# Cross attention with its scores eight units behind the maxima across batches, both as 64-row tiles on 128-key chunks, key-major maxima, and a ring of three single banks

## The chip, the core and the metric

The kernel runs on one core of a Trainium2 chip. Its time is the device time of one launch in microseconds (us). A core has TensorE (PE in the profile, its weight loads PEld), VectorE (DVE), ScalarE (ACT), GpSimd (POOL) and SyncE (SP), which here only issues DMAs. TensorE's clock has two levels, 1.2 and 2.4 GHz; PEclk is the share of the higher one that was granted.

## What is computed

Four transformer layers are run one after the other on 32 batches of 100 tokens with 128 channels. Three of them hold a cross attention of 16 heads of 8 channels over a context of 1444 tokens (stages `cross0`, `cross1`, `cross3` below); the fourth, a single-headed one, is not touched.

```
def mha(q, k, v):
    d = C // H                                    # 128 // 16
    scores = einsum('bqhd,bkhd->bhqk', qh, kh) / sqrt(d)
    attn = softmax(scores, axis=-1)               # over 1444 keys
    return einsum('bhqk,bkhd->bqhd', attn, vh)
...
q = h @ q_w + q_b;  kv = context @ kv_w + kv_b    # cross0: context as it is
kv_c = _ln(context) @ W_kvc + b_kvc               # cross1: context layer-normed
xkv = _ada_ln(x_kv, t_vec, Wss_kv, bss_kv)        # cross3: layer-normed, then scaled and shifted by batch
```

## The kernel before, in words

`build` runs the stages in sequence. `cross_attend` is one stage: for every engine a program of 32 periods, one per batch, with the body `period(b, ...)` (L963 on TensorE and its sisters on the other engines). In period b three batches are in work: the scores, exponentials and products with the values of batch b; the maxima of batch b+1; and the preparation of batch p = b+2, whose context (and its normalisation) is loaded for b+3.

- Preparation. TensorE turns the normalised context (L949, only cross1 and cross3), ScalarE copies it out (L1083, L1086), TensorE projects keys (L961, `project_k`, three blocks of 484, 484 and 476 keys) and values (L968). A key is kept as three bf16 parts whose sum is the fp32 value: ScalarE writes part 0 (L1092), VectorE the rest (L1126), GpSimd splits the rest into parts 1 and 2 (`split_rest`, L492 and L493). Queries are split likewise by GpSimd alone (`split`, L497, L498, L492, L493).
- Packing. SP then copies the parts into the layout for the products, `q_packed` and `k_packed`: per half a of the heads six terms of eight rows (`slot_rows`), so 12 DMAs for the queries (L848) and 12 for the keys (L855), all counted by the semaphore `packed_in`. A key DMA reads 64 rows and writes 8 partitions. There are three slots of the packed tensors, but one set of parts: GpSimd (L878) and ScalarE (L1090) do not touch the parts for p before the packing of the batch before has landed, and `maxima(0)` of batch b+1 waits for the packing of b+1.
- Units. 12 chunks of 121 keys times 2 halves of the head pairs give NU = 24 units u. `scores(u)` (L1004): four matmuls of 128 rows x 121 keys x 200 columns. `maxima(u)` (L1025): two concurrent matmuls on 64-row tiles with tokens on the partitions, 2 x 482 keys. VectorE reduces these to two columns (L1178, 100 x 964), ScalarE takes the exponential of 800 columns (L1107), `values(u)` (L1038) multiplies with the values, fp32, on four 32-column tiles. Scores and maxima take turns in three slots of two PSUM banks each (`slot_of_s`, `slot_of_m`), so each waits for the other's reader.
- Shift. At the head of period b VectorE finishes the maxima of b (L1163 on), TensorE turns them (L975), VectorE copies them (L1171), and SP writes them into `q_packed` (L836); only then can `scores(0)` of b start. The projections of p are done in the same place.

The order is fixed by the program: each engine runs its own list, and semaphores join them. Two lines matter below:

```
pool.wait_ge(packed_in, at(p * NPACK))                 # before the split of the queries of p
pe.wait_ge(packed_in, at((n + 1) * NPACK))             # in maxima(0), n = b + 1
```

## Time and profile before

| | us |
|---|---|
| median of 3 runs | 7076.38 (7055.99 to 7077.07) |
| profiled execution, whole time | 7069.1 |
| its span | 7067.4 |
| TensorE, VectorE, ScalarE, GpSimd busy | 5197.8, 4330.0, 2950.5, 1524.4 |
| granted clock of TensorE, mean | 0.807 |

The span runs from the first to the last instruction. The three cross-attention stages lie at 560 to 2170 us, about 2300 to 3990 us and 5430 to 7010 us of it. An engine's busy time is an average over stages; what a period costs is read from the distance of the same instruction in consecutive periods.

### The profile page before, as it was taken

How to read it: one execution, taken by the hardware profiler on the slowest of the kernel's cores; microseconds unless marked ns; L12 is line 12 of the kernel's file. 1: busy time of each engine (PE TensorE's matmuls, PEld its weight loads, DVE VectorE, ACT ScalarE, POOL GpSimd, SP SyncE). 2: the span in 40 equal slices, each digit the busy share in tenths (PEclk: the TensorE clock that was granted, in tenths of full speed). 3: DMA queues.
4: the chain of work that ended last, by engine and by line, in shares of the span. 5: the costliest groups of instructions: out<-in, count | busy, mean ns of one | idle time of the engine just before them, and what ended most of it. 6: DMA issues, size and time to landing. Idle time of an engine off the chain costs nothing. (4 is left out here: it accounts for less than half of the span.)

```text
span 7067.4 us, 127283 instructions
## 1 busy us (share of the span) xinstructions
PE 5197.8 (74%) x42256; PEld 3061.9 (43%) x42256; DVE 4330.0 (61%) x7955; ACT 2950.5 (42%) x4202; POOL 1524.4 (22%) x1808
## 2 busy tenths in 40 slices
PE   3654889989854553888888886466685688888887
PEld 2322555555532331544544453255453355444554
DVE  2645778888822554877777783222224577777785
ACT  1221555555532120555555553233221355555554
POOL 1102111111101103333333320000001433333330
PEclk6556999999976555989999997577776799999998
DMA  1202333333300202333333330033200333333331
GB/s 29 39 9 58 72 77 77 78 74 78 62 4 2 43 16 39 74 66 68 70 68 65 69 61 4 14 101 97 69 0 1 74 67 68 71 68 72 67 69 34
DMA packets 326351, 384.51 MB, mean 54 GB/s; under 512 B 164788, under 2 KB 231860, under 8 KB 325592
## 3 DMA queue, kind: packets, MB, share of 16 engines
q1 hardware_dynamic: 301784, 306.28, 21.9%
q0 software_dynamic: 24064, 71.14, 4.3%
q8 instruction: 362, 5.93, 0.4%
q14 instruction: 141, 1.16, 0.1%
HBM read 126.14 MB, written 1.64 MB: 18 GB/s over the span
## 5 line engine op out<-in xcount | busy, mean ns | idle before, releaser
L1178 DVE TENSOR_REDUCE cross_block_max<-cross_psum 100x2 f32<-100x964 f32 x2304 | 2596.5, 1153 | 679.6 <-PE cross_psum L1025 672.0
L1107 ACT ACTIVATE cross_prob<-cross_psum 121x800 f32<-121x800 f32 (+1 forms) x2304 | 1915.1, 838 | 1387.6 <-PE cross_psum L1004 1378.5
L1004 PE MATMUL cross_psum<-cross_q_packed,cross_k_packed 128*121 128x200 bf16 (+1 forms) x9216 | 1359.2, 274 | 350.4 <-DMA cross_q_packed<-cross_shift_rows 271.5
L1004 PEld LDWEIGHTS cross_psum<-cross_q_packed,cross_k_packed 128*121 128x121 bf16 (+1 forms) x9216 | 889.1, 142 | 998.9 <-issue 548.8
L1025 PE MATMUL cross_psum<-cross_k_packed,cross_q_packed 64*100 64x482 bf16 x4608 | 1001.8, 432 | 162.8 <-ACT cross_v_and_ones L1098 45.4
L1038 PE MATMUL cross_psum<-cross_prob,cross_v_and_ones 121*32 121x200 f32 x18432 | 1032.0, 346 | 0.5 <-ACT cross_prob L1107 0.5
L1038 PEld LDWEIGHTS cross_psum<-cross_prob,cross_v_and_ones 121*32 121x32 f32 x18432 | 499.9, 111 | 344.4 <-issue 229.8
L1025 PEld LDWEIGHTS cross_psum<-cross_k_packed,cross_q_packed 64*100 64x100 bf16 x4608 | 290.4, 123 | 557.1 <-ACT cross_prob L1107 229.0
L905 POOL TENSOR_TENSOR cross_rstd<-cross_var_eps,cross_minus_half 121x12 f32<-121x12 f32 x64 | 147.1, 2298 | 1126.6 <-DVE cross_var_eps L1151 1126.6
L961 PE MATMUL cross_psum<-cross_ctx_channels,cross_w 128*128 128x484 f32 (+1 forms) x576 | 316.2, 676 | 72.0 <-DMA cross_ctx_channels<-in_ctx_t 39.9
L493 POOL TENSOR_TENSOR cross_k_part<-cross_k_rest,cross_k_part 128x484 bf16<-128x484 f32 (+1 forms) x288 | 315.6, 1096 | 52.6 <-POOL cross_k_part L492 52.6
L1092 ACT ACTIVATE cross_k_part<-cross_psum,bias_columns 128x484 bf16<-128x484 f32 (+1 forms) x288 | 186.4, 661 | 317.7 <-PE cross_psum L961 160.8
L693 ACT ACTIVATE self_prob<-self_psum 100x800 f32<-100x800 f32 x128 | 105.4, 836 | 458.4 <-PE self_psum L664 458.4
L968 PEld LDWEIGHTS cross_psum<-cross_w,cross_ctx_channels 128*121 128x121 f32 (+1 forms) x2304 | 268.3, 185 | 45.5 <-issue 45.5
L1308 PE MATMUL attend_psum<-attend_prob_turned,attend_ctx_tokens 121*128 121x100 f32 (+1 forms) x768 | 170.0, 419 | 157.0 <-DMA attend_ctx_tokens<-in_ctx_n 157.0
L1126 DVE SCALAR_TENSOR_TENSOR cross_k_rest<-cross_psum,bias_columns,cross_k_part 128x484 f32<-128x484 f32 (+1 forms) x288 | 194.4, 714 | 145.7 <-ACT cross_k_part L1092 143.5
L949 PE MATMUL cross_psum<-constants,cross_ctx_tokens 121*128 121x121 f32 (+1 forms) x768 | 119.5, 315 | 219.2 <-POOL cross_ctx_tokens L918 126.9
L497 POOL CAST cross_q_part<-q_channels 128x100 bf16 (+1 forms) x96 | 26.0, 271 | 1161.5 <-DMA cross_k_packed<-cross_k_part 1161.5
L968 PE MATMUL cross_psum<-cross_w,cross_ctx_channels 128*121 128x128 f32 (+1 forms) x2304 | 268.8, 274 | 0.0
L644 PE MATMUL self_psum<-self_k_packed,self_q_packed 128*100 128x100 bf16 x1024 | 118.5, 292 | 166.5 <-DVE self_minus_max L703 84.3
L1308 PEld LDWEIGHTS attend_psum<-attend_prob_turned,attend_ctx_tokens 121*128 121x128 f32 (+1 forms) x768 | 162.3, 325 | 162.3 <-issue 156.5
L1377 DVE COPY attn_channels<-attend_psum 128x100 f32 (+1 forms) x32 | 8.4, 261 | 328.3 <-PE attend_psum L1308 328.3
(210 smaller groups left out, 5631.5 us busy)
## 6 DMA issues: line engine op xcount, KB each, us to landing
cross_k_packed<-cross_k_part SPq DMA_DIRECT2D x1152, 180.5 KB
cross_ctx_tokens<-in_ctx_n POOLq DMA_DIRECT2D x64, 665.5 KB, 7.8
cross_ctx_channels<-in_ctx_t POOLq DMA_DIRECT2D x32, 722.0 KB, 4.6
attend_ctx_channels<-in_ctx_t SPq DMA_DIRECT2D x32, 722.0 KB, 7.6
attend_ctx_tokens<-in_ctx_n SPq DMA_DIRECT2D x32, 665.5 KB
cross_q_packed<-cross_q_part SPq DMA_DIRECT2D x1152, 12.5 KB
self_q_packed<-self_q_part SPq DMA_DIRECT2D x192, 50.0 KB
self_k_packed<-self_k_part SPq DMA_DIRECT2D x192, 50.0 KB
```

Source lines behind the costliest of these rows:

```text
L493: link(pool.tensor_tensor(parts[2], rest, parts[1], ALU.subtract))
L905: pool.tensor_tensor(rstd[:, :], ve[:, :], half[:, :], ALU.pow).then_inc(rstd_ready, 1)
L961: pe.matmul(ps[:, 2 * t + 1, 0:kn], W[:, 0:P], xt[:, k0:k0 + kn], start=True, stop=True).then_inc(k_ps, 1)
L968: mm = pe.matmul(ps[0:kn, 2 * t, (c % 4) * P:(c % 4 + 1) * P], xt[:, k0:k0 + kn], W[:, P:2 * P], start=True, stop=True)
L1004: mm = pe.matmul(flat[0:kn, base + 200 * i:base + 200 * (i + 1)], kx[r][:, pr, k0:k0 + kn], qx[r][:, pr, :], start=True, stop=True)
L1025: mm = pe.matmul(ps[0:TOK, 2 * slot_of_m(u) + a, 0:MAXK], qx[rn][rows, pr, a * TOK:(a + 1) * TOK], kx[rn][rows, pr, k0:k0 + MAXK], start=T ...
L1038: mm = pe.matmul(ps[32 * j:32 * j + 32, SUM, half_ * 2 * TOK:(half_ + 1) * 2 * TOK], v[r][0:kn, c0:c0 + 32], prob[0:kn, u % RING, j * 2 * ...
L1092: act.activation(kp[0][:, k0:k0 + kn], ps[:, 2 * t + 1, 0:kn], ACT.Identity, bias=col(bk)).then_inc(k1_ready, 1)
L1107: act.activation(prob[0:kn, u % RING, :], flat[0:kn, base:base + 2 * GT], ACT.Exp, scale=ISQ).then_inc(prob_ready, 1)
L1126: dve.scalar_tensor_tensor(krest[:, k0:k0 + kn], ps[:, 2 * t + 1, 0:kn], col(bk), kp[0][:, k0:k0 + kn], ALU.add, ALU.subtract).then_inc(re ...
L1178: dve.tensor_reduce(bmax[:, 2 * u:2 * u + 2], ps[0:TOK, 2 * slot_of_m(u):2 * slot_of_m(u) + 2, 0:MAXK], AX.X, ALU.max).then_inc(max_done, 1)
L1308: mm = pe.matmul(ps[:, 6, 0:TOK], xn[0:rows_of[c], c, :], probT[0:rows_of[c], c, :], start=(c == 0), stop=(c == CHUNKS - 1))
```

## The change

The change rewrites `cross_attend` only; nothing else but a constant column `tail` (zero for the 92 repeated rows of the last chunk) is added. What it does:

- Units stay 24 but hold 128 keys (12 x 128 = 1536 columns; the last chunk starts at key 1316, and its repeated keys have zero values and zero ones). Scores and maxima are now the same product: eight matmuls of 64 rows x 128 keys x 100 columns, two concurrent row tiles, keys on the partitions. `q_packed` loses its zero half.
- VectorE reduces 128 x 800 to 128 x 25 with a transposed read (`apply_transpose`), so a partition holds the maximum over 32 keys of one column. At the head of a period one reduction folds the 12 chunks, TensorE turns the result in unit 1, VectorE makes two parts of it, and SP sends them to DRAM and from there back into `q_packed` (one DMA, a wait, four DMAs).
- Scores of batch b run in units 8 to 23 of period b and 0 to 7 of period b+1 (LATE = 8). Maxima keep banks 0 to 3; scores, the turned maxima, and the turned context, keys and values share banks 4 to 6 as a ring of single banks. ScalarE takes the exponential in two pieces of 400 columns.
- The context is turned in units 3 to 5, keys are projected in units 6 to 8 (cross0: 3 to 5), values in units 11 to 13, instead of all at the head of the period.
- ScalarE evicts the keys as fp32 in `krest`, and GpSimd makes all three parts: 12 operations on 512 columns a batch, where 6 on 484 (476) stood.

```
-                            if prep and normed:
-                                for t in range(3):
-                                    turn(t)
-                            if prep:
-                                project_k(0)
-                            if now:
-                                turn_shift()
...
+            LATE = 8
+            TURN_AT = 1
+            T_AT = (3, 4, 5) if normed else ()
+            K_AT = (6, 7, 8) if normed else (3, 4, 5)
+            V_AT = (11, 12, 13)
...
+                            def maxima(u):
+                                if u == 0:
+                                    pe.wait_ge(packed_in, at((n + 1) * NPACK))
+                                pe.wait_ge(max_done, at(n * NU + u - 1))
...
+                                    mm = pe.matmul(flat[:, o:o + TOK], kx[rn][rows, pr, k0:k0 + P], qx[rn][rows, pr, :],
+                                                   start=True, stop=True, tile_position=(a * SLOT, 0))
...
+                            def scores(u):
+                                us, rs = (u - LATE, r) if u >= LATE else (u - LATE + NU, (r + 2) % 3)
+                                if us == 0:
+                                    pe.wait_ge(shift_in, at((b + 1) * 64))
+                                bank_empty("S", u, 0, b)
+                                bank_empty("S", u, 1, b)
...
+                            for u in range(NU):
+                                if nxt:
+                                    maxima(u)
+                                if now and u == TURN_AT:
+                                    turn_maxima(u)
+                                if prep and u in T_AT:
+                                    turn(u, T_AT.index(u))
+                                if prep and u in K_AT:
+                                    project_k(u, K_AT.index(u))
+                                if prep and u in V_AT:
+                                    project_v(u, V_AT.index(u))
+                                if exists("S", u, b):
+                                    scores(u)
...
+                            def keys(u, t):
...
+                                act.activation(krest[:, t * TBLK:(t + 1) * TBLK], ps[:, bank_of("K", u, t, r), :], ACT.Identity,
+                                               bias=col(bk)).then_inc(k_ready, 1)
...
+                                for t in range(3):
+                                    k = slice(t * TBLK, (t + 1) * TBLK)
+                                    pool.wait_ge(k_ready, at(p * 3 + t + 1))
+                                    pool.sem_inc(passed, 1)
-                                    split_rest(pool, klink, [part[:, k0:k0 + kn] for part in kp], krest[:, k0:k0 + kn])
+                                    split(pool, klink, krest[:, k], [part[:, k] for part in kp], krest[:, k])
...
+                                    dve.tensor_reduce(bmax[:, u, :], flat[:, base:base + 2 * GT].rearrange("p (k i) -> p k i", i=32),
+                                                      AX.X, ALU.max, apply_transpose=True).then_inc(max_done, 1)
```

On SP, one period of cross0 before. Names: `shift_rows` are the turned maxima, `score_ps` counts finished score units, `kparts_ready` GpSimd's key parts; "waits" is what the row waits for, x12 a count.

```order
L836 DMA cross_q_packed<-cross_shift_rows 2x8x100 [waits cross0_shift_ready]
L836 DMA cross_q_packed<-cross_shift_rows 2x8x100
L840 ISA
L841 ISA [waits cross0_score_ps]
L844 DMA cross_q_packed<-cross_zeros 2x8x100 [waits cross0_qparts_ready]
L844 DMA cross_q_packed<-cross_zeros 2x8x100
L848 DMA cross_q_packed<-cross_q_part 8x8x100 x12
L850 ISA
L851 ISA [waits cross0_k1_ready]
L855 DMA cross_k_packed<-cross_k_part 8x8x1444 [waits cross0_kparts_ready]
L855 DMA cross_k_packed<-cross_k_part 8x8x1444 x11
```

And the same period of the changed kernel:

```order
L866 ISA [waits cross0_shift_chain]
L867 DMA cross_shift_flat<-cross_shift_parts 50x2x32 [waits cross0_shift_in]
L868 ISA
L872 DMA cross_q_packed<-cross_shift_flat 2x400 [waits cross0_flat_in]
L872 DMA cross_q_packed<-cross_shift_flat 2x400 x3
L876 ISA
L877 ISA [waits cross0_score_ps]
L880 DMA cross_q_packed<-cross_zeros 2x800 [waits cross0_qparts_ready]
L880 DMA cross_q_packed<-cross_zeros 2x800
L883 DMA cross_q_packed<-cross_q_part 8x8x100 x12
L889 DMA cross_k_packed<-cross_k_part 8x8x1536 [waits cross0_kparts_ready]
L889 DMA cross_k_packed<-cross_k_part 8x8x1536 x11
```

The order of the queue is kept; the wait for `score_ps` (all scores of batch b-1) was met at the end of period b-1 and is now met by unit 7 of period b, and the key DMAs are longer rows.

On GpSimd, one block of the keys of cross0 before, in the middle of its loop (the REGISTER_ALU and ISA rows are waits and counts):

```order
L898 ISA
L492 CAST cross_k_part<-cross_k_rest 128x484 [waits cross0_rest_ready]
L150 ISA
L493 TENSOR_TENSOR cross_k_part<-cross_k_rest,cross_k_part 128x484 [waits cross0_kparts_ready]
L150 REGISTER_ALU
```

And in the changed kernel:

```order
L499 CAST cross_k_part<-cross_k_rest 128x512 [waits cross0_k_ready]
L152 ISA
L500 TENSOR_TENSOR cross_k_rest<-cross_k_rest,cross_k_part 128x512 [waits cross0_kparts_ready]
L152 REGISTER_ALU
L494 CAST cross_k_part<-cross_k_rest 128x512 [waits cross0_kparts_ready]
L152 REGISTER_ALU
L495 TENSOR_TENSOR cross_k_part<-cross_k_rest,cross_k_part 128x512 [waits cross0_kparts_ready]
L152 REGISTER_ALU
```

Two operations in a row became four, each waiting for the one before.

## Rows read from the trace of the kernel before

**Rows 1.** Page, groups by line: busy, mean ns | idle before, releaser.

```profile
L1178 DVE TENSOR_REDUCE cross_block_max<-cross_psum 100x2 f32<-100x964 f32 x2304 | 2596.5, 1153 | 679.6 <-PE cross_psum L1025 672.0
L1004 PE MATMUL cross_psum<-cross_q_packed,cross_k_packed 128*121 128x200 bf16 (+1 forms) x9216 | 1359.2, 274 | 350.4 <-DMA cross_q_packed<-cross_shift_rows 271.5
```

**Rows 2.** Line L1171, once a period: cross0, 25 of cross1, cross3; starts.

```profile
L1171 DVE CAST cross_shift_rows<-cross_psum x32: 249/250/251, 663.1 to 1956.5; 32x100 bf16<-32x100 f32 x32
L1171 DVE CAST cross_shift_rows<-cross_psum x25: 249/250/252, 2833.5 to 3953.1; 32x100 bf16<-32x100 f32 x25
L1171 DVE CAST cross_shift_rows<-cross_psum x32: 249/250/251, 5577.4 to 6990.5; 32x100 bf16<-32x100 f32 x32
```

**Rows 3.** Timeline, two units of cross0: start us, us, what, [idle before <-releaser].

```profile
1036.29 0.56 PE L1004 MATMUL cross_psum<-cross_q_packed,cross_k_packed 128*121 128x200 bf16 x4
1036.78 0.41 PE L1025 MATMUL cross_psum<-cross_k_packed,cross_q_packed 64*100 64x482 bf16 x2
1036.88 1.66 ACT L1107 ACTIVATE cross_prob<-cross_psum 121x800 f32<-121x800 f32 x2 [0.97 <-PE cross_psum L1004]
...
1037.11 0.55 PE L1004 MATMUL cross_psum<-cross_q_packed,cross_k_packed 128*121 128x200 bf16 x4
1037.22 2.23 DVE L1178 TENSOR_REDUCE cross_block_max<-cross_psum 100x2 f32<-100x964 f32 x2 [0.40 <-PE cross_psum L1025]
...
1038.11 0.89 PE L1038 MATMUL cross_psum<-cross_prob,cross_v_and_ones 121*32 121x200 f32 x16
1038.93 0.56 PE L1004 MATMUL cross_psum<-cross_q_packed,cross_k_packed 128*121 128x200 bf16 x4
```

**Rows 4.** Timeline of cross0, SP's queue and ScalarE's first key eviction.

```profile
1006.81 1.76 ACT L1092 ACTIVATE cross_k_part<-cross_psum,bias_columns 128x484 bf16<-128x484 f32 x3 [3.84 <-DMA cross_k_packed<-cross_k_part]
1012.12 7.94 SPq L848 DMA_DIRECT2D cross_q_packed<-cross_q_part  x12
1020.35 9.38 SPq L855 DMA_DIRECT2D cross_k_packed<-cross_k_part  x12
1047.53 1.77 ACT L1092 ACTIVATE cross_k_part<-cross_psum,bias_columns 128x484 bf16<-128x484 f32 x3 [3.72 <-DMA cross_k_packed<-cross_k_part]
```

**Rows 5.** Timeline of cross3, the same places, with GpSimd's first operation after the landing.

```profile
5751.86 0.27 POOL L497 CAST cross_q_part<-q_channels 128x100 bf16 x1 [8.62 <-DMA cross_k_packed<-cross_k_part]
5770.43 9.48 SPq L855 DMA_DIRECT2D cross_k_packed<-cross_k_part  x12
5797.27 0.27 POOL L497 CAST cross_q_part<-q_channels 128x100 bf16 x1 [2.14 <-DMA cross_k_packed<-cross_k_part]
```

**Rows 6.** DMA view of 1018 to 1048 us in cross0: queue, packets, MB, share.

```profile
q1 hardware_dynamic: 1224, 2.28, 40.7%
```

**Rows 7.** Windows of the first self attention: us, busy by engine, PEclk, DMA share, GB/s.

```profile
300.00:330.00 30.00, 17.78 (x136) 11.90 (x136) 19.10 (x41) 6.82 (x8) 5.84 (x8) 0.50 0.23 42
```

**Rows 8.** Groups by line and form: GpSimd's splits of the keys.

```profile
L493 POOL TENSOR_TENSOR cross_k_part<-cross_k_rest,cross_k_part 128x484 bf16<-128x484 f32 x192 | 211.1, 1100 | 35.4 <-POOL cross_k_part L492 35.4
L492 POOL CAST cross_k_part<-cross_k_rest 128x484 bf16<-128x484 f32 x192 | 113.1, 589 | 89.0 <-DVE cross_k_rest L1126 61.3 <-POOL cross_k_part L493 27.5
```

**Rows 9.** Timeline of the self attention: 16 matmuls of 100 columns.

```profile
299.85 1.62 PE L644 MATMUL self_psum<-self_k_packed,self_q_packed 128*100 128x100 bf16 x16
```

**Rows 10.** Groups by line and form: ScalarE, a narrower reduction, TensorE's projections.

```profile
L703 DVE TENSOR_REDUCE self_minus_max<-self_psum 100x4 f32<-100x400 f32 x256 | 124.6, 562 | 69.4 <-PE self_psum L644 61.3 <-DVE attn_channels L525 8.1
L1092 ACT ACTIVATE cross_k_part<-cross_psum,bias_columns 128x484 bf16<-128x484 f32 x192 | 125.3, 663 | 300.8 <-PE cross_psum L961 152.7 <-DMA cross_k_packed<-cross_k_part 148.0
L1083 ACT ACTIVATE cross_ctx_channels<-cross_psum,modulation 128x484 f32<-128x484 f32 x64 | 46.0, 751 | 199.1 <-PE cross_psum L949 150.4 <-issue 48.5
L1341 ACT ACTIVATE attend_prob_turned<-attend_psum 121x400 f32<-121x400 f32 x64 | 29.7, 503 | 312.7 <-PE attend_psum L1299 312.7
```

**Rows 11.** Timeline of cross0: two key projections of 484 keys, fp32.

```profile
1005.04 1.80 PE L961 MATMUL cross_psum<-cross_ctx_channels,cross_w 128*128 128x484 f32 x4
```

555 lines of the change are left out of this document (276 added, 279 removed).

## Prediction

> **What bounds the kernel now.** I read the groups by line first. VectorE's reduction of the maxima is the largest of all, 2304 of 1153 ns, with 680 us of idle time before it, nearly all of it waiting for TensorE [rows 1]. So VectorE is busiest, but it waits too. The timeline of two units shows why: from 1036.29 to 1038.93 us two units take 2.64 us, 1.32 each; VectorE works 2.23 of it, ScalarE 1.66, and TensorE runs scores, maxima, scores, maxima, two groups of values in turn, about 2.45 [rows 3]. 24 units are 31.7 us. But line L1171, which runs once a period, stands (1956.5 - 663.1) / 31 = 41.7 us apart in cross0, (3953.1 - 2833.5) / 24 = 46.7 in cross1 and (6990.5 - 5577.4) / 31 = 45.6 in cross3, 46.2 without its last three [rows 2]. So 10 to 15 us of each period lie at its head, where projections, the shift and its DMA stand in a row; the DMA of the shift alone costs TensorE 272 us in all [rows 1].
>
> The timeline of SP's queue shows a second limit, which hangs on no engine's share. In cross0 ScalarE evicts keys at 1006.81 after 3.84 us of waiting for the packing of the batch before. SP issues the next packing of keys from 1020.35, and ScalarE goes on at 1047.53, again after a wait (3.72 us) for that packing [rows 4]. From the first issue to the landing that is 27.2 us, and in cross3 from 5770.43 to 5797.27 it is 26.8 [rows 5]. So there is a loop from landing to landing: split and issue, then burst. In cross0 it is 13.5 + 27.2 = 40.7 us, which is the period there. In cross3 it is (5770.43 - 5751.86) 18.6 + 26.8 = 45.4, just about the period. The kernel before already stands at this loop or within a microsecond of it. The whole question is what the change does to it.
>
> **Part 1, what is removed.** The head of the period goes: the shift has units 1 to 8 to land in (about 12 us, against a reduction, two parts, a small store, a wait and four small DMAs, some 8 us), projections stand between units, scores and maxima no longer share slots. Were the units the bound, I would count per unit on VectorE: 964 columns cost 1153 ns and 400 cost 562 [rows 1, 10], so 1.05 ns a column and 0.98 us for 800. On ScalarE: 400 columns cost 503 ns [rows 10], twice that is 1.01 us, where 0.83 stood. On TensorE: the two maxima tiles run side by side (two of 482 columns in 0.41 us) [rows 3], so eight products of 100 columns are four pairs; a pair costs at least 128 columns of weights at the high clock, 0.055 us, so 0.22 to 0.25 for a group of eight, twice, plus 0.41 for values: 0.9. With ring waits I take 1.2 us a unit, 29 us for 24, and 7 us (cross0) to 10 us (with the turned context) for the projections: periods of 36, 39 and 39 us. This cover is what the change aims at, and it counts only if the packing loop is shorter.
>
> **Part 2, what is added to the loop.** Count from a landing L. Unit 0's maxima wait for it, and GpSimd's split of the next queries waits for the same. In the old program the key projection stood at once behind; now it is in unit 3 (cross0) or unit 6.
>
> TensorE has been idle and starts at the low clock: 16 products of 100 columns took 1.62 us in the self attention at a granted clock of 0.50, 0.089 each [rows 7, 9]. A group of eight in pairs is then 4 x 0.107 = 0.43 us or a little more. Units 0 and 2 take 0.9 each, unit 1, with the turned maxima and two groups of values, 2.8: L + 4.6. In cross0 maxima and key projection of unit 3 (0.9 us at the high clock [rows 11], 1.3 in between) give its result at L + 6.4; ScalarE evicts 512 columns with a bias in 0.69 (484 take 663 ns [rows 10]): keys of block 0 at L + 7.3. In cross1 and cross3 units 3 to 5 each hold a turned block, 0.6 to 0.8 us of ScalarE [rows 10] beside 1.0 of exponentials, about 1.8 a unit: unit 6 starts at L + 10.5, block 0 at L + 12.5.
>
> GpSimd then splits: two casts (589 ns) and two subtractions (1100 ns) for 484 columns [rows 8], times 1.06 for 512, plus four waits of 0.18 to 0.3: 4.4 us a block, 13.2 for three, in a row. ScalarE's blocks come faster than that. Parts are ready at L + 20.5 in cross0 and L + 25.7 in the others. Before, six operations did it, 6.5 us in all.
>
> SP is the other branch. It issues the queries only when all scores of batch b-1 are done, which LATE has put into unit 7: L + 13.3 in cross0, L + 14.1 in the others. Then two zero DMAs and 12 of the queries, 0.66 each, 9.3 us in all (12 took 7.94 [rows 4]). The keys can be issued at L + 22.8 and L + 23.6. The later branch counts: L + 22.8 (SP) in cross0, L + 25.8 (GpSimd) in cross1 and cross3.
>
> Then the burst. It moves 1536 columns instead of 1444. Is its time bytes or packets? In the DMA view the queue moved 2.28 MB at a share of 40.7% of 16 engines in 30 us, 11.7 GB/s for a busy engine [rows 6]; in the self attention, whose rows have 800 bytes against 2888, 42 GB/s at a share of 0.23 are 11.4 GB/s [rows 7]. The rate does not depend on the row's length, so bytes count: 27.1 x 1.064 = 28.8 us.
>
> The Trainium skill has a rule that says otherwise: DMA: Bandwidth & Descriptors, How a descriptor splits into AXI transactions, has a descriptor that does not start on a 256-byte boundary pay for the whole first transaction. By it rows of 2888 bytes touch 12 or 13 transactions and rows of 3072 bytes exactly 12, and the burst would stay at 27 us; no run here shows it yet. It is the third rival below.
>
> **The sum.** Periods: cross0 22.8 + 28.8 = 51.6; the others 25.8 + 28.8 = 54.6, both above the 36 and 39 of part 1. So the gain of part 1 is all covered by a longer loop, and the engines wait some 15 us a period for `packed_in`. A stage has 31 loops: 31 x (51.6 - 41.7) = 307 us, 31 x (54.6 - 46.7) = 245, 31 x (54.6 - 46.2) = 260. At the ends the last 56 units run free of the loop, about 65 us a stage against 79, and the first packing comes some 7 us later: -20 us for the three. The sum is 7069 + 812 - 20 = 7861 us on the profiled execution, which lies 7 us under the median of the runs. I say 7860.
>
> Bounds: the pace of units 0 to 7 may be 1.1 us a unit less if the clock is high at once (-2.5 us a period, -230) or 2 us more (+190); the burst is 26.8 at the least by today's rows (-190) and, if the context load of cross0 falls into it, 30 (+40 in cross0).
>
> The one operation that the trace does not show is the transposed reduction. Below, 0.98 us, since nothing makes it cheaper than a plain one over as many columns; above, I take double, 1.9. The plain rows are nearer, and at 1.2 us a unit it is covered either way. (The Trainium skill, Vector Engine (DVE) Microarchitecture Reference, The reshape front-end and per-opcode configuration, has the transposing array keep one element per cycle and lane; by that it is 0.98, and the sum is the same.)
>
> **Rivals.**
> 1. The loop does not bind, and the kernel is faster. For: the profile puts 10 to 15 us at the head of each period, and all of it goes. Against: it needs a burst of about 15 us, where all that I see is 26.8 to 27.2. Periods 36, 39, 39: 7069 - 31 x (5.7 + 7.7 + 7.2) = 6430. It decides from a burst under 19 us on.
> 2. Between these, a burst of 19 to 21 us leaves the time as it is.
> 3. The burst stays at 27.1 (aligned rows): 93 x 1.7 less, 7700.
> 4. The transposed reduction takes 1.9 us. VectorE then has 24 x 1.96 + 1.3 for the fold + 4.4 for the sums + 5.5 for statistics, 58 us in cross1 and cross3 and 53 in cross0: 7069 + 31 x (11 + 11 + 12) = 8120. It decides from 1.75 us on.
> 5. The 64-row tiles do not run side by side when each has its own weight load. Against: the maxima of today do. A group of eight costs 0.22 more at the high and 0.43 at the low clock, 5 us more on the way to unit 7: 8300.
>
> **Numbers.** Chances: forecast 0.61; rival 1 0.08, 2 0.03, 3 0.14, 4 0.08, 5 0.06. About 0.3%, 21 us, is what a measurement of this kernel can tell from no change. Slower by more than that: 0.61 + 0.14 + 0.08 + 0.06 = 0.89; same 0.03; faster 0.08. The range runs from the forecast with a quick start and the short burst, 7450, to rival 4 and the forecast with slow early units, 8150; it leaves out rivals 1, 2 and 5, 0.17.
>
> **What would show it.** Right: line L867 or L1013, once a period, at 51.6, 54.6, 54.6 us; TensorE idle before L1006 for about 15 us a period, released by the DMA of `k_packed`; first key DMA 22.8 and 25.8 us behind GpSimd's first cast of the queries; GpSimd's key operations at about 4.4 us a block; burst 28.8; the reduction L1178's successor at 0.98 us; a lower mean clock than 0.807, since TensorE idles. Wrong: if TensorE waits at `maxima(0)` for little, the loop was not the bound; if the burst is far from 28.8, the rate argument fails; if keys come out of ScalarE much later than L + 7.3 and L + 12.5, the early units were misjudged.

## The result, and the profile after

The changed kernel takes 8121.48 us (median of 4 runs, 8110.22 to 8127.77), the kernel before 7070.91 beside it: a ratio of 1.149, 95% interval 1.146 to 1.151. It is slower, by 260 us more than the 7860 forecast, inside the range. The profiled execution has a span of 8126.1 us against 7067.4.

The groups by line of the changed kernel (busy, mean ns | idle before, releaser):

```profile
L1193 DVE TRANSPOSE_TENSOR_REDUCE cross_block_max<-cross_psum 128x25 f32<-128x800 f32 x2304 | 2256.0, 1001 | 2313.9 <-PE cross_psum L1006 2298.9
L1140 ACT ACTIVATE cross_prob<-cross_psum 128x400 f32<-128x400 f32 x4608 | 2064.7, 501 | 2023.9 <-PE cross_psum L1050 1982.3
L1006 PE MATMUL cross_psum<-cross_q_packed,cross_k_packed 64*128 64x100 bf16 x18432 | 911.9, 225 | 1588.3 <-DMA cross_k_packed<-cross_k_part 1300.7
L499 POOL CAST cross_q_part<-q_channels 128x100 bf16 (+1 forms) x96 | 25.6, 266 | 1342.7 <-DMA cross_k_packed<-cross_k_part 1342.7
```

VectorE's reduction costs 340 us less than in [rows 1] and waits 1634 us more, for the maxima's products (L1006). These wait 1301 us for the packing's DMA: 95 us before the first maxima of the three stages, and 1206 us, 13.0 us each, in the 93 loops. So no engine has become the bound.

The turned shift (L1013, once a period) gives the periods. Timeline of TensorE, its first and last occurrence in cross0, cross1 and cross3:

```profile
682.07 0.47 PE L1013 MATMUL cross_psum<-constants,cross_chunk_max 128*128 128x128 f32 x1
2356.49 0.30 PE L1013 MATMUL cross_psum<-constants,cross_chunk_max 128*128 128x128 f32 x1 [1.02 <-ACT cross_prob L1140]
3275.75 0.47 PE L1013 MATMUL cross_psum<-constants,cross_chunk_max 128*128 128x128 f32 x1
4964.60 0.30 PE L1013 MATMUL cross_psum<-constants,cross_chunk_max 128*128 128x128 f32 x1 [1.03 <-ACT cross_prob L1140]
6330.97 0.47 PE L1013 MATMUL cross_psum<-constants,cross_chunk_max 128*128 128x128 f32 x1
8023.50 0.30 PE L1013 MATMUL cross_psum<-constants,cross_chunk_max 128*128 128x128 f32 x1 [1.03 <-ACT cross_prob L1140]
```

Each stage begins and ends with a load of weights by SP (561.1 and 2416.9 in cross0 after the change). With it and the once-a-period lines, L1171 of [rows 2] before and L1013 after, a stage falls into start, 31 periods, and end:

| us | start | 31 periods | of one | end |
|---|---|---|---|---|
| cross0 before | 102.3 | 1293.4 | 41.7 | 32.5 |
| cross0 after | 121.0 | 1674.4 | 54.0 | 60.5 |
| cross1 before | 124.9 | 1426.0 | 46.0 | 33.2 |
| cross1 after | 140.1 | 1688.9 | 54.5 | 61.7 |
| cross3 before | 124.7 | 1413.1 | 45.6 | 32.2 |
| cross3 after | 141.0 | 1692.5 | 54.6 | 60.2 |
| sum of the differences | +50 | +923 | | +85 |

That is 1058 us, all of the difference. The last of the 31 has no packing left to wait for (38.4, 36.5 and 37.6 us), so one loop in the middle is longer than the average: 54.8, 55.1, 55.2 us.

A burst is the time from the first key DMA of a batch to the landing of its last DMA. One loop of cross1, by the timeline (GpSimd's first cast of the queries starts at a landing; rows of ScalarE, SP and TensorE follow; an SPq row spans the issue of its DMAs, not their landing):

```profile
3824.97 0.27 POOL L499 CAST cross_q_part<-q_channels 128x100 bf16 x1 [7.50 <-DMA cross_k_packed<-cross_k_part]
...
3836.84 0.69 ACT L1115 ACTIVATE cross_k_rest<-cross_psum,bias_columns 128x512 f32<-128x512 f32 x1 [1.17 <-PE cross_psum L1029]
...
3839.20 1.30 SPq L880 DMA_DIRECT2D cross_q_packed<-cross_zeros  x2
...
3840.54 7.87 SPq L883 DMA_DIRECT2D cross_q_packed<-cross_q_part  x12
...
3850.62 9.30 SPq L889 DMA_DIRECT2D cross_k_packed<-cross_k_part  x12
...
3879.69 0.52 PE L1006 MATMUL cross_psum<-cross_q_packed,cross_k_packed 64*128 64x100 bf16 x8 [8.98 <-DMA cross_k_packed<-cross_k_part]
```

From the landing the first keys are out of ScalarE at 12.6 us (3836.84 + 0.69), SP starts the zeros at 14.2 and is through with the queries at 23.4, GpSimd is done later, and the first key DMA starts at 25.7. The burst takes 29.1, and TensorE stands still for the last 9 of it, in most loops for 12 to 17, at the least for 4 and at the most for 21. This is the loop that stood in [rows 5] with 18.6 + 26.8. In cross0:

```profile
1385.66 0.27 POOL L499 CAST cross_q_part<-q_channels 128x100 bf16 x1 [27.21 <-DMA cross_k_packed<-cross_k_part]
...
1399.86 1.32 SPq L880 DMA_DIRECT2D cross_q_packed<-cross_zeros  x2
1401.22 7.87 SPq L883 DMA_DIRECT2D cross_q_packed<-cross_q_part  x12
...
1409.30 9.75 SPq L889 DMA_DIRECT2D cross_k_packed<-cross_k_part  x12
1411.12 0.55 POOL L918 DMA_DIRECT2D cross_ctx_channels<-in_ctx_t  x1 [4.84 <-PE cross_psum L1037]
```

There SP is last, at 23.6; the next landing is at 1440.76, so the burst takes 31.5 where [rows 4] had 27.2, and the context load starts inside it.

Medians over the loops of a stage in the changed kernel: first key DMA 23.3, 25.5 and 26.0 us behind the landing, burst 31.7, 29.2 and 29.2.

### The profile page after: what moved, and what is told of

It reads as the page before. It is cut to its first block and busy times, and to the rows that moved or that the text cites. A ratio compares the mean times of both kernels' runs of the same rounds, so it can differ in the third digit from the quotient of the medians.

```text
span 8126.1 us, 181852 instructions
## 1 busy us (share of the span) xinstructions
PE 4849.1 (60%) x65296; PEld 3000.2 (37%) x65296; DVE 3895.3 (48%) x7508; ACT 3066.9 (38%) x6506; POOL 2070.6 (25%) x2487
## 5 line engine op out<-in xcount | busy, mean ns | idle before, releaser
L1193 DVE TRANSPOSE_TENSOR_REDUCE cross_block_max<-cross_psum 128x25 f32<-128x800 f32 x2304 | 2256.0, 1001 | 2313.9 <-PE cross_psum L1006 2298.9
L1140 ACT ACTIVATE cross_prob<-cross_psum 128x400 f32<-128x400 f32 x4608 | 2064.7, 501 | 2023.9 <-PE cross_psum L1050 1982.3
L1006 PE MATMUL cross_psum<-cross_q_packed,cross_k_packed 64*128 64x100 bf16 x18432 | 911.9, 225 | 1588.3 <-DMA cross_k_packed<-cross_k_part 1300.7
L1006 PEld LDWEIGHTS cross_psum<-cross_q_packed,cross_k_packed 64*128 64x128 bf16 x18432 | 571.3, 104 | 2090.9 <-issue 1509.9
L1062 PE MATMUL cross_psum<-cross_prob,cross_v_and_ones 128*32 128x200 f32 x18432 | 1186.6, 381 | 74.6 <-issue 49.9
L1050 PE MATMUL cross_psum<-cross_q_packed,cross_k_packed 64*128 64x100 bf16 x18432 | 908.5, 223 | 354.5 <-ACT cross_prob L1140 288.7
L1050 PEld LDWEIGHTS cross_psum<-cross_q_packed,cross_k_packed 64*128 64x128 bf16 x18432 | 566.4, 103 | 781.9 <-ACT cross_prob L1140 565.8
L1062 PEld LDWEIGHTS cross_psum<-cross_prob,cross_v_and_ones 128*32 128x32 f32 x18432 | 527.9, 120 | 337.1 <-issue 92.5
L1029 PE MATMUL cross_psum<-cross_ctx_channels,cross_w 128*128 128x512 f32 x576 | 362.0, 713 | 72.2 <-ACT cross_k_rest L1115 40.9
L1037 PE MATMUL cross_psum<-cross_w,cross_ctx_channels 128*128 128x128 f32 x2304 | 383.6, 317 | 6.7 <-ACT cross_v_and_ones L1119 6.7
L500 POOL TENSOR_TENSOR cross_k_rest<-cross_k_rest,cross_k_part 128x512 f32<-128x512 f32 x288 | 333.1, 1157 | 52.2 <-POOL cross_k_part L499 52.2
L495 POOL TENSOR_TENSOR cross_k_part<-cross_k_rest,cross_k_part 128x512 bf16<-128x512 f32 x288 | 332.8, 1155 | 53.1 <-POOL cross_k_part L494 53.1
## 6 DMA issues: line engine op xcount, KB each, us to landing
cross_q_packed<-cross_q_part SPq DMA_DIRECT2D x1152, 12.5 KB
```

What stands on the lines that cost most here:

```text
L495: link(pool.tensor_tensor(parts[2], rest, parts[1], ALU.subtract))
L500: link(pool.tensor_tensor(rest, value, parts[0], ALU.subtract))
L1006: mm = pe.matmul(flat[:, o:o + TOK], kx[rn][rows, pr, k0:k0 + P], qx[rn][rows, pr, :], start=True, stop=True, tile_position=(a * SLOT, 0))
L1029: pe.matmul(ps[:, bank_of("K", u, t, r), :], W[:, 0:P], xt[:, t * TBLK:(t + 1) * TBLK], start=True, stop=True).then_inc(k_ps, 1)
L1037: mm = pe.matmul(ps[:, bank, c * P:(c + 1) * P], xt[:, k0:k0 + P], W[:, P:2 * P], start=True, stop=True)
L1050: mm = pe.matmul(ps[:, bank_of("S", u, a, r), i // 2 * TOK:(i // 2 + 1) * TOK], kx[rs][rows, pr, k0:k0 + P], qx[rs][rows, pr, :], start=Tr ...
```

## The experiments

**Theory:** the period is this loop, landing to first key DMA plus burst, and the burst is carried by half of the DMA engines. **Rivals:** the wait is a by-product and units, reduction or clock set the period; the burst is limited by something else. Three numbers behind a kernel are its mean periods (31 of them) in cross0, cross1 and cross3; the changed kernel has 54.0, 54.5, 54.6 us. Kernels without a ratio were run once; executions of one kernel lie within 0.6% of each other here. The name of each kernel stands behind the word Measured; the expectations use these names.

### Half of the key packing

```diff
-                                    for j in range(TERMS):
+                                    for j in range(TERMS // 2):
                                         sp.dma_start(kx[rp][slot_rows(a, j), :, :],
```

> The changed kernel without half of the key packing (terms 3, 4 and 5 of both heads of a pair are not copied; those rows keep what they held, so the scores are others). Loop theory: a period is the time from a landing to the first key DMA (23.7 us in cross0, 25.6 in cross1, 26.2 in cross3 in the profile of the changed kernel) plus the burst (31.4, 29.2, 29.3 there). Half the bytes are half the burst, about 15.5, 14.7, 14.7, so periods of 39, 40 and 41 us, where 54.8, 55.1 and 55.2 stand, and about 8126 - 31 x (15.5 + 14.8 + 14.3) = 6740 us in all. Rival 1, the wait for the packing is a by-product and units, reduction or clock set the period: 8120, as it was. Rival 2, the loop goes but the units then run at the pace of the stage's tail, 1.77 us a unit at half the clock: periods of 46 or more, about 7300.

Measured (`half_keys`): 7175.84 us, periods 43.4, 45.5, 45.6. TensorE's wait for the packing fell from 1301 us to:

```profile
PE cross_psum L1006 <- DMA cross_k_packed<-cross_k_part: 324.8, 72, 21.6
```

(total, times, longest). The wait is no by-product: a time within 1.5% of the kernel before comes back with half the bytes. The size was wrong, since half the bytes took more than half the burst: 20.9 us in cross0, and 18.5 in cross1 and cross3, where no context load lies in it and 14.7 was expected; why stays open. So the loop still held in cross0 (23.0 + 20.9), and in cross1 and cross3 it was nearly level with the units: 26.4 + 18.5 = 45 us, with TensorE waiting for the packing some 3.5 us in about two of three periods, where the kernel of 16 rows below, whose loop no longer holds TensorE, has 44. The 45.5 lies near rival 2's 46, but not for its reason: the mean granted clock over these periods was 0.87, not 0.50.

### Rows of 1444 columns

```diff
-                                        sp.dma_start(kx[rp][slot_rows(a, j), :, :],
-                                                     kp[K_PART[j]][a * SLOT:(a + 1) * SLOT, :]).then_inc(packed_in, 16)
+                                        sp.dma_start(kx[rp][slot_rows(a, j), :, 0:CTX],
+                                                     kp[K_PART[j]][a * SLOT:(a + 1) * SLOT, 0:CTX]).then_inc(packed_in, 16)
```

> The changed kernel, but each key DMA copies 1444 of the 1536 columns of a row (2888 of 3072 bytes; each row still starts on a multiple of 3072 bytes; the last chunk then holds 92 old columns). Bytes count: the burst is 29.2 x 0.94 = 27.5 us in cross1 and cross3 and 29.5 in cross0, 1.8 to 1.9 less a period, 8126 - 170 = 7956 us. Alignment counts: a row of 2888 bytes on a 256-byte boundary is 12 pieces of 256, as one of 3072 is, so the burst stays and the time is 8120 to 8126.

Measured (`rows_1444`): 7890.02 us, periods 51.5, 52.3, 52.2; burst 29.0 in cross0, 26.8 in cross1 and cross3. Alignment as the cause of a cheap long row is out: the rows start on the same boundaries as those of 3072 bytes, and the burst fell. It is that of the kernel before (26.8), whose rows of the same length followed each other every 2888 bytes. From 2888 to 3072 bytes a row it grows by 9%, for 6.4% more bytes; why by more stays open.

### Keys before queries on SP's queue

```diff
+                                sp.wait_ge(kparts_ready, at((p + 1) * NKPART))
...
                                 sp.wait_ge(qparts_ready, at((p + 1) * NQPART))
...
-                                sp.wait_ge(kparts_ready, at((p + 1) * NKPART))
...
```

The 12 key DMAs move with their wait.

> The changed kernel with the order on SP's queue turned: keys are issued as soon as their parts are ready, then zeros and queries. It asks which branch is last in cross0, where the profile has the parts ready about 21 us behind the landing and the first key DMA at 23.7, behind 9.4 us of query DMAs. Loop theory with SP as the last branch in cross0: keys start 2.7 us earlier there and not in cross1 and cross3; but the 0.15 MB of queries then queue behind the keys on the same DMA engines, some 1.6 us at the burst's rate: cross0 -1.1 a period, the others +1.6, in all 8126 - 35 + 100 = 8190 us. If SP's issue alone counted and the queries' bytes did not: 8126 - 84 = 8040. If the loop does not bind: 8126.

Measured (`keys_first`): 8312.59 us, periods 54.2, 57.2, 57.2. In cross0 the keys start 20.1 us behind the landing instead of 23.3, so SP was the last branch there, by 3.2 us; in cross1 and cross3 nothing moves (25.9, 26.3), so GpSimd's parts were last. But the burst to the last landing grows to 35.0, 32.1 and 31.8, by 2.6 to 3.3 us, where 1.6 had been estimated from bytes. The query rows have 200 bytes; that such small rows cost more than their bytes would explain it, and is not shown.

### The context load of cross0 earlier

```diff
                                     split(pool, klink, krest[:, k], [part[:, k] for part in kp], krest[:, k])
+                                    if t == 1 and load and not normed:
+                                        load_channels(b + 3)
...
-                            elif load:
+                            elif load and not prep:
                                 load_channels(b + 3)
```

> The changed kernel with the context load of cross0 issued between GpSimd's second and third block of keys, not behind the third, so that it is mostly done when the key DMAs start. Theory, that load is what makes cross0's burst 31.6 us where cross1 and cross3 have 29.2: burst 29.2, 8126 - 31 x 2.4 = 8050 us, cross1 and cross3 as they were. Rival, cross0's burst is longer for another reason (more of the engines' work beside it): 8126.

Measured (`context_early`): 8263.46 us, cross0 58.1, the others unchanged. The edit held up more than it moved: the load waits for the values' projection in units 11 to 13 (L1039), and on GpSimd the third block of keys is queued behind it.

```profile
1426.16 0.55 POOL L918 DMA_DIRECT2D cross_ctx_channels<-in_ctx_t  x1 [9.14 <-PE cross_psum L1039]
1427.29 0.62 POOL L499 CAST cross_k_part<-cross_k_rest 128x512 bf16<-128x512 f32 x1
...
1431.46 9.22 SPq L889 DMA_DIRECT2D cross_k_packed<-cross_k_part  x12
```

GpSimd waits 9.14 us, and the first key DMA comes 30.1 us behind the landing (median), not 23.3. The burst is 29.0 then, as in cross1. Both terms of the loop moved separately, and a period in the middle of the stage follows their sum (59.1). The load in the burst is worth 2.7 us.

### Half of the reduction

```diff
+                                    nb = NBLK if u // 2 % 2 == 0 else 1
-                                    dve.tensor_reduce(bmax[:, u, :], flat[:, base:base + 2 * GT].rearrange("p (k i) -> p k i", i=32),
+                                    dve.tensor_reduce(bmax[:, u, 0:nb], flat[:, base:base + nb * 32].rearrange("p (k i) -> p k i", i=32),
                                                       AX.X, ALU.max, apply_transpose=True).then_inc(max_done, 1)
...
```

The maxima left out are replaced by a constant 60, and the exponent is scaled down by 16, so the results are others.

> The changed kernel with half of the reduction of the maxima left out: in the units of every second chunk only 32 of 800 columns are reduced, about 0.9 us less in 12 of 24 units (a floor stands in for what is not reduced, and the exponent is scaled down by 16). VectorE has 11 us less a period. Loop theory: only what lies between the landing and the end of unit 7 can count, four shortened units of at most 0.5 each, so 0 to 2 us a period: 7940 to 8126 us. If VectorE's reduction were the bound (the fourth rival of the prediction): 8126 - 93 x 11 = 7100.

Measured (`half_reduction`): 8057.4 us, periods 52.0, 54.1, 54.4. Eleven microseconds a period less on VectorE gave 2.0, 0.4 and 0.2. The reduction is not the bound. Even the 2.0 of cross0 are not the early units: the first key DMA stays 23.5 us behind the landing, and the burst falls from 31.7 to about 29.4, as the context load is now issued with the first key DMA and no longer a microsecond behind it.

### Rows interleaved, one DMA over 16 rows

```diff
-                                for a in range(2):
-                                    for j in range(TERMS):
-                                        sp.dma_start(kx[rp][slot_rows(a, j), :, :],
-                                                     kp[K_PART[j]][a * SLOT:(a + 1) * SLOT, :]).then_inc(packed_in, 16)
+                                for j in range(TERMS):
+                                    sp.dma_start(kx[rp][j:P:STEP, :, :], kp[K_PART[j]][:, :]).then_inc(packed_in, 16)
```

`STEP` is 8. The query DMAs are changed likewise, and the two rows of the shift move to rows 6 and 7.

> The changed kernel with the packed rows laid out otherwise: dimension d of term j stands in row 8 d + j of a head's 64 rows, and the two rows of the shift in rows 6 and 7. Then one DMA writes 16 rows, 8 apart, for both heads of the pairs from all 128 rows of a part: 6 key and 6 query DMAs of twice the size instead of 12 and 12. The same bytes are moved and the same scores computed. Theory: in the burst the queue has a share of 41% of 16 engines, so a DMA whose outer dimension is 8 rows is carried by 8 of them, and one of 16 rows by 16. Burst 14.7 us (15.7 in cross0), SP issues queries in half the time, so the parts are the last branch everywhere: periods 21 + 15.7 = 36.7, 40.3, 40.9; 8126 - 31 x (18.1 + 14.8 + 14.3) = 6660 us. Rival 1: the port of the memory or the queue is the limit, not the number of engines: the burst stays at 29 and only cross0 gains 2.7 a period: 8040. Rival 2: the loop goes, and units at 1.77 us as in the tail set 46 us: 7300. The Trainium skill, DMA: Bandwidth & Descriptors, Why a DMA increments its semaphore by 16 and not by 1, has a DMA run on the largest number of engines up to 16 that divides both outer sizes, which agrees with the theory; no run here shows it yet.

Measured (`rows16`): 6932.93 us, ratio 0.980, interval 0.978 to 0.981. Faster than both kernels, with the same bytes moved. Periods 39.9, 44.1, 43.7. TensorE's waits in this kernel (total, times, longest; L1003 is the maxima, L1047 the scores, L1059 the values):

```profile
PE cross_psum L1003 <- DMA cross_k_packed<-cross_k_part: 62.7, 7, 19.9
PE cross_psum L1003 <- issue: 145.3, 53, 3.9
PE cross_psum L1047 <- issue: 71.8, 28, 3.9
PE cross_psum L1059 <- issue: 56.2, 26, 3.8
```

Of the 63 us for the packing 51 stand before the first maxima of the three stages, and 12 in the 93 periods: the loop (22.8 + 16.6 in cross0) is level with the units now and no longer holds TensorE. The expected 6660 us missed, because the units are slower than that. A large part of TensorE's idle time, 273 us in all, ends with nothing that the profile shows ("issue").

### The same spacing, 8 rows in a DMA

```diff
-                                for j in range(TERMS):
-                                    sp.dma_start(kx[rp][j:P:STEP, :, :], kp[K_PART[j]][:, :]).then_inc(packed_in, 16)
+                                for a in range(2):
+                                    for j in range(TERMS):
+                                        sp.dma_start(kx[rp][a * SLOT + j:(a + 1) * SLOT:STEP, :, :],
+                                                     kp[K_PART[j]][a * SLOT:(a + 1) * SLOT, :]).then_inc(packed_in, 16)
```

> rows16, but the keys again as 12 DMAs of 8 rows each (8 apart), one for each head of the pairs; the queries stay 6 DMAs of 16 rows. rows16 changed two things at once, the rows' spacing and how many rows one DMA writes. Theory, the number of rows decides over how many DMA engines it runs: 8 rows, 8 engines, the queue's share in the burst at about half of 16 again, burst 29 to 31 us. The first key DMA then comes as the parts are ready, 21 us behind the landing in cross0 and 25.6 to 26 in the others: periods of 52.6, 55 and 55.2, 8126 - 31 x 2.4 = 8050 us. Rival, the spacing alone spreads the writes: burst 16, 6940 us.

Measured (`strided8`): 7633.0 us, periods 46.9, 50.6, 50.5; bursts 26.9, 25.0, 24.7. Windows of ten microseconds inside a burst of cross1 (us, busy by engine, granted clock, DMA share, GB/s), first of the changed kernel:

```profile
3852.00:3862.00 10.00, 8.82 (x190) 5.61 (x188) 8.52 (x25) 7.07 (x17) 0.00 (x0) 0.89 0.51 88
3862.00:3872.00 10.00, 4.47 (x80) 2.42 (x80) 5.47 (x11) 3.45 (x8) 7.96 (x8) 0.79 0.52 98
```

of the kernel with 8 rows, 8 apart:

```profile
3883.00:3893.00 10.00, 8.73 (x187) 5.20 (x186) 8.51 (x25) 7.16 (x17) 0.00 (x0) 0.87 0.53 111
```

and of the one with 16 rows:

```profile
3873.00:3883.00 10.00, 9.07 (x178) 5.81 (x176) 9.16 (x26) 6.71 (x16) 0.00 (x0) 0.83 0.95 200
```

Eight rows: half of the engines, wherever the rows lie. Sixteen: all of them, and 200 GB/s instead of 111. The spacing by itself is worth something too, 4.2 to 4.5 us of 29.2 at the same share, which had not been expected; the expected 8050 was too long by that. By the Trainium skill, DMA: Bandwidth & Descriptors, Why a DMA increments its semaphore by 16 and not by 1, the engine count is the largest up to 16 that divides both outer sizes; these windows agree, 0.51 to 0.53 against 0.95.

### The kernel before with interleaved keys

```diff
-                                for a in range(2):
-                                    for j in range(TERMS):
-                                        sp.dma_start(kx[rp][slot_rows(a, j), :, :],
+                                for j in range(TERMS):
+                                    sp.dma_start(kx[rp][j:P:STEP, :, :], kp[K_PART[j]][:, :]).then_inc(packed_in, 16)
...
```

The rows of the queries and of the shift are placed to match.

> The kernel before with the packed rows of the keys laid out as in rows16: dimension d of term j in row 8 d + j, 6 key DMAs of 16 rows instead of 12 of 8. The 12 query DMAs stay (8 rows each). rows16 had bursts of 16.6 us at the most, so the loop of the kernel before falls from 40.7 to about 13.5 + 15 = 29 us in cross0 and from 45.4 to 34 in cross3, under 24 units of 1.32 us (31.7) plus a head. Theory, the kernel before was at this loop: its engines win what they waited for the packing, 3 to 4 us a period (ScalarE's 3.84 and 3.72 in cross0), 7070 - 93 x 3.5 = 6745 us; the change would then be a loss even without the loop, against 6933. Rival, the head of the period holds it by itself and the loop was only equal to it: within 1 us a period, 6980 to 7070, and the change is then worth 50 to 140 us once the loop is out of the way.

Measured (`before_rows16`): 7025.94 us, ratio 0.993, interval 0.991 to 0.994. The burst fell to 13.3 us in cross0, and the period stayed: 41.3, 46.1, 45.7 (41.7, 46.0, 45.6 before). The line of the shift in cross0, to set beside [rows 2]:

```profile
L1170 DVE CAST cross_shift_rows<-cross_psum x32: 249/250/251, 649.1 to 1929.3; 32x100 bf16<-32x100 f32 x32
```

39 of the 47 us won lie in the three starts. So the kernel before was level with the loop, not held by it. And the change is worth something where the loop is short: 6933 against 7026, 1.3% (`rows16` also has 6 query DMAs of 16 rows, this kernel keeps 12 of 8).

### Half of the reduction, with interleaved rows

The same edit as above, in the kernel of 16 rows a DMA.

> The same cut of the reduction in rows16, whose periods are 40.3, 44.8 and 44.2 us where 36, 39 and 39 had been estimated for a kernel bound by its units. If VectorE sets the pace there (24 x 0.98, the sums 4.9, statistics 5, the fold of the chunks and the wait for TensorE behind each), it falls by up to 11 us a period until the loop of about 37 holds it: 3 in cross0, 7 in the others, 6933 - 31 x 17 = 6400 us. If the ring of single banks, ScalarE and TensorE set it: over 6850.

Measured (`rows16_half_reduction`): 6770.63 us, periods 39.0, 42.4, 40.6: 0.9, 1.8 and 3.1 less for the 11 us. VectorE has a part in the pace of rows16, not the main one. In cross0 the loop may be what stops the gain: landing to first key DMA plus burst is still 22.3 + 16.2 us.

### The end of a stage

```diff
                                 if exists("S", u, b):
                                     scores(u)
+                                    if not nxt:
+                                        warm(u)
```

`warm` issues eight products of the same shapes into the banks of the maxima, once all maxima of the stage are reduced.

> rows16, and in the last units of a stage, where no maxima are left, TensorE gets eight products of 100 columns more behind each group of scores, into the banks of the maxima, which nobody reads. The end of a stage, from the last turned maxima to the next stage, is 60 us in the changed kernel and in rows16, where it was 36 in the kernel before (by the turned shift); its units take 1.77 us at a granted clock of 0.50, with TensorE and ScalarE waiting for each other in turn, where the full period has 1.12 at 1.00. Theory, the low clock makes the tail slow, since the ring of three single banks lets scores and exponentials only alternate and TensorE idles: with the clock up, scores 0.35 instead of 0.52 and values 0.89 instead of 1.56, units of about 1.35, 32 of them, three stages: 6933 - 40 = 6893 us. Rival, the ring's round trip holds the pace at any clock, or the clock stays down: 6933, and up to 6970 with the added products in the way.

Measured (`rows16_tail`): 6922.5 us, ratio 0.978, interval 0.975 to 0.981, which overlaps that of rows16 (0.978 to 0.981): the whole can't be told from it. The ends can, 48.5, 50.0 and 49.1 us where rows16 has 60.5, 61.0 and 60.7. Windows in the end of cross1, first the changed kernel:

```profile
4990.00:5000.00 10.00, 7.66 (x104) 3.73 (x98) 0.00 (x0) 5.63 (x13) 0.00 (x0) 0.50 0.01 2
```

with the added products:

```profile
4150.00:4160.00 10.00, 7.48 (x199) 5.04 (x200) 1.91 (x3) 7.33 (x17) 0.00 (x0) 1.00 0.01 2
```

and the kernel before:

```profile
4265.00:4275.00 10.00, 10.00 (x138) 6.42 (x136) 0.00 (x0) 8.52 (x12) 0.00 (x0) 0.90 0.01 2
```

In the changed kernel TensorE is idle a quarter of the time and at a granted clock of 0.50, the lower of its levels (1.2 GHz), and ScalarE is busy 56%. With the added products, 199 where 104 were executed, TensorE stays at 1.00 and ScalarE comes to 73%. The kernel before kept TensorE full at 0.90 and ScalarE at 85%. From exponential to exponential a unit behind the last turned maxima takes 1.65 us in the changed kernel, 1.30 with the added products and 0.86 in the kernel before. The end is 28 us a stage longer than before, in three parts: 11 to 12 are clock, as this run shows; about 6 are the seven more units that LATE leaves behind the turned maxima (31 for 24, at 0.86); and the rest, some 10, is the longer unit at the high clock. There the timeline shows scores and exponentials taking turns in the ring of three single banks, but no run had more banks. Of the expected 40 us the ends gave 35; cross3's periods in this execution took back 14.

### Statistics and projections earlier

What held rows16 at 44 us in cross1? GpSimd's timeline there:

```profile
3887.65 2.30 POOL L921 TENSOR_TENSOR cross_rstd<-cross_var_eps,cross_minus_half 128x12 f32<-128x12 f32 x1 [15.06 <-DVE cross_var_eps L1174]
...
3895.87 1.04 POOL L933 TENSOR_TENSOR cross_ctx_tokens<-cross_ctx_tokens,cross_mean_rstd 128x512 f32<-128x512 f32 x1
3896.85 0.27 POOL L499 CAST cross_q_part<-q_channels 128x100 bf16 x1
```

It waits for VectorE's variances of unit 20 and normalises until 3896.9, and only then takes the next queries, without waiting for a landing.

```diff
-            T_AT = (3, 4, 5) if normed else ()
-            K_AT = (6, 7, 8) if normed else (3, 4, 5)
+            T_AT = (0, 1, 2) if normed else ()
+            K_AT = (3, 4, 5) if normed else (2, 3, 4)
-            STATS_AT, AGGR_AT = 11, 17
+            STATS_AT, AGGR_AT = 8, 14
```

> rows16_tail, and the turned context in units 0 to 2, the key projection in units 3 to 5 (2 to 4 in cross0), and the statistics of the next context from unit 8 instead of 11, their end from 14 instead of 17. rows16 has periods of 40.3, 44.8 and 44.2 us. In cross1 and cross3 its statistics end behind unit 20, 38 us behind the landing, and GpSimd's normalisation (2.3 for the power, six operations of 1.04, the waits) then runs to about 48, beyond the next landing, where unit 3 needs it; in cross0 the loop is 22.8 + 16.6 = 39.4. Theory, these two hold it: cross0 1.2 a period less, the others 2.5, 6893 - 31 x 6.2 = 6700 us. Rival, the units' own pace (VectorE 31 of 45 us, waits for the ring, gaps in TensorE's instructions) holds it: within 30 us of rows16_tail.

Measured (`best`): 6804.54 us, ratio 0.961, interval 0.958 to 0.964; periods 41.3, 41.3, 42.2. Cross1 and cross3 won 2.9 and 1.9, cross0 lost 1.4: with its key projection one unit earlier SP started the zeros 18.9 us behind the landing, not 16.0. Why units 0 to 7 became slower stays open. The last run undoes that part (`K_AT = (3, 4, 5)` everywhere):

> best, with the key projection of cross0 back in units 3 to 5. In best cross1 and cross3 won 3.0 and 2.1 us a period against rows16_tail (41.6 and 42.4 for 44.6), and cross0 lost 1.6 (42.0 for 40.4; 1421 us for 1377 in all), where only the key projection had moved. Theory: the two edits do not touch each other, since the stages run one after the other, and cross0 goes back to 1377: 6804 - 44 = 6760 us. Rival, cross0's slower period has come from elsewhere (the statistics and the context are not in it, so only the code's place is left): 6804.

Measured (`best2`): 6760.58 us, ratio 0.955, interval 0.953 to 0.958; cross0 back at 39.6. This is the fastest version found, 4.5% faster than the kernel before: the whole change, with rows that 16 DMA engines carry, products in the tail, and the statistics earlier. What is left shows in its single periods. Nine in a row in cross1, from shift to shift, take 39.4, 44.0, 43.5, 39.4, 43.9, 39.6, 39.5, 42.8 and 40.1 us, and each of the four long ones holds an idle stretch of TensorE of 2.5 to 3.3 us that nothing in the profile ends. On the products of maxima, scores and values such stretches come to 217 us in this kernel. No run tried their cause.

## Why the prediction was right or wrong, point by point

- **The bound before.** "At this loop or within a microsecond of it" was right as a distance and read too strongly. The interleaved kernel before shows that heads and units hold its period by themselves. For the forecast this did no harm: a longer loop counts from the point where it is level.
- **Units of the changed kernel.** Rival 1's periods of 36, 39 and 39 were too low. Freed of the loop, rows16 has 39.9, 44.1 and 43.7. The single times were right (reduction 1001 ns on average and 0.96 back to back, exponential 501 ns for 503). Two steady units took 2.24 us by the timeline, for 2.4 estimated. What was not counted is GpSimd's normalisation as a chain of its own; moved earlier, with the projections, it gave 2 to 3 us. Then 19 of the 31 periods of cross1 take 39 to 40 us, as estimated, and the longer ones hold the unexplained stretches of TensorE; what causes those stays open.
- **Keys ready.** Keys of block 0 were forecast at 7.3 and 12.5 us behind the landing; the loop of cross1 shows 12.6, and the median of cross0 is 7.4. GpSimd's 4.4 us a block held.
- **SP's branch.** The queries were to be through at 23.6 in cross1 (measured 23.4); the terms given, 14.1 + 9.3, make 23.4, and 13.3 + 9.3 make 22.6 for the 22.8 of cross0. In cross0 23.3 is the median. The choice of the later branch, SP in cross0 and GpSimd in the others, was right: keys_first moved the first and not the second.
- **The burst.** The first mis-sized term. 28.8 by bytes; 29.2 in cross1 and cross3, and 31.7 in cross0. The bound "if the context load falls into it, 30" was the right mechanism, taken as an exception and too small: it falls in every time, for 2.5 to 2.7 us. Bytes alone do not size the rest: rows of 3072 bytes took 9% longer for 6.4% more. And the share of 40.7% in [rows 6] was used for a rate only. Over 30 us with 27.2 of burst in them it makes some 45% of 16 engines in the burst, which was a sign that 8 carry it, and that the short burst of rival 1 was one change of layout away. Rival 3 (aligned rows, 27.1) is out by rows_1444 and by the 29.2.
- **Periods.** 51.6, 54.6, 54.6 forecast; 54.0, 54.5, 54.6 on average. The middles of the stages give +923 us, not +812. Cross0 is 74 of the 111 missing, by its burst and the branch before it. The other 37 are in the periods before: the sum took 46.7 and 46.2 us, the pace in the middle of a stage, times all 31, where the averages over 31 are 46.0 and 45.6. The wait for `packed_in`, forecast at about 15 us a period, is 13.0.
- **The ends.** The step that failed. "-20 us for the three" has the wrong sign: by the once-a-period lines it is +135 (50 in the starts, 85 in the ends). In the prediction's own terms, from the last landing to the end of the stage, 65 us were to stand against 79; measured are 100, 99 and 99 against 77, 76 and 73. The first packing was to land 7 us later; it lands within about 2 us of where it did, and the 50 us in the starts lie behind it, in the first loop. The 65 us for the last 56 units are 1.16 us each, less than the 1.2 taken for a full period. The 24 with maxima took about 1.5, and those behind them, where the clock falls to 0.50, 1.65 on average. rows16_tail shows the part that is clock.
- **Rival 4** (a reduction of 1.9 us) would also have given 8120, the measured number, for a reason that is not there: 1001 ns, and half_reduction gains 0.8%. A total that fits a rival proves nothing. That the measured 8121 lies inside the range owes something to luck as well: its upper end was set by this rival, and the forecast with slow early units alone would have ended at 8050. **Rival 5** is out as well. Timeline of the changed kernel at the high clock:

```profile
3832.59 0.36 PE L1050 MATMUL cross_psum<-cross_q_packed,cross_k_packed 64*128 64x100 bf16 x8
...
3832.79 0.34 PE L1006 MATMUL cross_psum<-cross_q_packed,cross_k_packed 64*128 64x100 bf16 x8
```

The next group starts 0.20 us behind the last, so eight products take what four pairs take (0.22 estimated).

- **Clock.** 0.735 for 0.807, as forecast in direction.

812 - 20 had to become 923 + 135. The loop, its branches and the sign of the whole held; burst and tail were too small.

## What to carry to other kernels

When a profile shows a wait for a DMA that depends on the landing of the one before, add that loop up link by link before a schedule is tuned around it, and compare it with the engines' pace. Look at the DMA share in a burst: near one half meant here that 8 of 16 engines carried it, and a layout that lets one DMA write 16 rows was worth 1190 us, more than all reordering. A deeper overlap moves work out of the head and into the tail; price the fill and the drain with their own unit pace and clock.

## What the runs showed of the hardware that was not expected

- Two GB/s figures for the same bytes and nearly the same share: 8 destination rows side by side 88 to 98, 8 apart 111. The burst was 29.2 and 24.7 to 25.0 us.
- A burst with rows of 3072 bytes instead of 2888 took 9% longer for 6.4% more bytes.
- VectorE's subtraction and addition in the finish became slower though neither changed, from 372 and 371 ns in the kernel before to:

```profile
L525 DVE TENSOR_TENSOR cross_own_head<-cross_own_head,cross_denominators 128x200 f32<-128x200 f32 x96 | 67.1, 699 | 3.3
L527 DVE TENSOR_TENSOR attn_channels<-cross_own_head,bias_columns 128x200 f32 (+1 forms) x96 | 50.7, 528 | 12.6
```

They now run at unit 10, and in 58 of the 96 periods an operation of GpSimd runs at the same time. There the first takes 0.77 to 1.18 us and the second 0.62 to 0.74; in the other 38, with GpSimd idle, both take 0.37. In the last kernel none of them falls beside an operation of GpSimd, and all 96 take 0.37 again. So VectorE's two operations are slower beside GpSimd's; by which operand or port no run shows.
- The transposed reduction over 800 columns takes about as long as a plain one would by [rows 1, 10]: 0.98 us estimated, 1.00 measured.
